# The l2 norms of an attention layer applied to its scores instead of to q and k

### What is the reference?

```python
def l2norm(t):
    return t / jnp.maximum(jnp.linalg.norm(t, axis=-1, keepdims=True), 1e-12)

def attn_layer(x, Wqkv, qs, ksc, Wo):
    q, k, v = jnp.split(x @ Wqkv, 3, -1)            # each to heads of 64
    q = l2norm(q) * qs
    k = l2norm(k) * ksc
    q = q * cos * scale + rotate_half(q) * sin * scale
    k = k * cos * inv + rotate_half(k) * sin * inv
    sim = jnp.einsum('bhwie,bhwje->bhwij', bq, bk2) * QK_SCALE      # 8.0
    sim = jnp.where(mask, -jnp.finfo(sim.dtype).max, sim)
    attn = jax.nn.softmax(sim, -1)
    out = jnp.einsum('bhwij,bhwje->bhwie', attn, bv2)
    return out @ Wo
```

### What was edited?

- The rotated q and k are no longer multiplied by their inverse norms; the scores are made from them directly. `normalise` and the tile `qk` are gone, and `rot` has four buffers.
- The sums of squares come in another shape. For q, each of eight matmuls has 128 tokens' squares as its weights and one column of ones as its moving data, so that a query's norm lands in the query's partition. For k, eight matmuls with 32 columns of ones as weights repeat each key's norm over the 32 partitions of its row. Both lie side by side, 132 columns for each head of the pair.
- The logarithm and the inverse root take one instruction each for both heads.
- `front` multiplies the scores by k's factor and takes the negated maximum. q's factor, times 8, becomes the scale, and its product with the negated maximum the bias, of the exponential. As scale and bias are one number for each partition, the exponential becomes eight of 32 columns.
- The split of the squares in every eighth step is gone.
- `weighted` alternates between the two heads instead of doing four matmuls of each.
- The queues are ordered anew on VectorE, ScalarE and GpSimd.

```diff
...
@@ -144,9 +146,10 @@
-        rot = [t.rearrange("p (r t) -> p r t", r=2) for t in (scratch[:, TOK:2 * TOK], region_h[:, 7 * TOK:8 * TOK])]
-        swp = scratch[:, 2 * TOK:3 * TOK].rearrange("p (r t) -> p r t", r=2)
-        inv = [t.rearrange("p (r t) -> p r t", r=2) for t in (region_h[:, 6 * TOK:7 * TOK], k16_inv[:, 0:TOK])]
+        rot = [t.rearrange("p (r t) -> p r t", r=2) for t in (scratch[:, TOK:2 * TOK], region_h[:, 7 * TOK:8 * TOK],
+                                                              region_h[:, 6 * TOK:7 * TOK], k16_inv[:, 0:TOK])]
+        swp = [t.rearrange("p (r t) -> p r t", r=2) for t in (scratch[:, 2 * TOK:3 * TOK], swp_odd[:, :])]
+        inv = norm[:, :].rearrange("p (r h n) -> p r h n", r=4, h=2)
@@ -154,14 +157,10 @@
-        sq_low = rounded("sq_low", "scratch", 0, TOK).rearrange("p (r t) -> p r t", r=2)
-        sq_high = [rounded("sq_high_q", "pair_gt", 0, HALF), rounded("sq_high_k", "pair_eq", 0, HALF)]
-        headsum_r = sb("headsum_r", P, dt=F32R)
         xs_high, xs_low = (rounded(n, "region_h", HP * HALF + m * TOK, TOK) for m, n in ((0, "xs_high"), (1, "xs_low")))
         QKV = 3 * INNER
         w_high, w_low = rounded("w_high", "region_b", L3W_N + FIC * HALF, QKV), rounded("w_low", "l2w", 0, QKV)
 
-        qkr = qk[:, :].rearrange("p (r q t) -> p r q t", r=2, q=2)
...
@@ -531,7 +524,7 @@
-                    pe.wait_ge(S["a_ln"], l * 2 * STEPS + 2 * (k - 1))
+                    pe.wait_ge(S["a_ln"], l * STEPS + (k - 1))
@@ -547,22 +540,26 @@
-                for q in range(2):
-                    pe.wait_ge(S["a_swp"], l * 2 * STEPS + (2 * k + q + 1))
-                    pe.wait_ge(S["a_sq"], l * 2 * STEPS + (2 * k + q + 1))
-                    b = bank(2 * (k % 2) + q)
-                    count = split_squares(l, k)
-                    if count is None:
-                        mm(b, headsum, sq[:, q, :], True, True).then_inc(S["a_ss"], 1)
-                    else:
-                        mm(b, headsum_r[:, :], sq_high[q][:, :], True, False)
-                        pe.wait_ge(S["a_sl"], (count - 1) * 2 + (q + 1))
-                        mm(b, headsum_r[:, :], sq_low[:, q, :], False, True).then_inc(S["a_ss"], 1)
+                pe.wait_ge(S["a_swp"], l * 2 * STEPS + 2 * (k + 1))
+                pe.wait_ge(S["a_sq"], l * 2 * STEPS + 2 * (k + 1))
+                key = sq[:, 1, :].rearrange("p (t b s) -> p t b s", b=RT, s=SEQ)
+                for t in range(TH):
+                    for hh in range(2):
+                        rows = slice(hh * DH, (hh + 1) * DH)
+                        mm(bank(2 * (k % 2) + hh)[:, TH * SEQ + t:TH * SEQ + t + 1], sq[rows, 0, t * P:(t + 1) * P],
+                               headsum[rows, hh * DH:hh * DH + 1], True, True, skip_group_check=True)
+                for b in range(RT):
+                    for hh in range(2):
+                        rows = slice(hh * DH, (hh + 1) * DH)
+                        m = mm(bank(2 * (k % 2) + hh, slice(b * SEQ, (b + 1) * SEQ))[:, 0:TH * SEQ]
+                           .rearrange("p (t s) -> p t s", s=SEQ),
+                           headsum[rows, hh * DH:hh * DH + SEQ], key[rows, :, b, :], True, True, skip_group_check=True)
+                m.then_inc(S["a_ss"], 1)
 
             def scores(l, k):
                 if after(l, k, 1):
-                    pe.wait_ge(S["a_sub"], l * STEPS + k)
-                pe.wait_ge(S["a_qk"], l * 2 * STEPS + 2 * (k + 1))
+                    pe.wait_ge(S["a_sm"], l * STEPS + k)
+                pe.wait_ge(S["a_rot"], l * 2 * STEPS + 2 * (k + 1))
@@ -571,7 +568,7 @@
-                                   qkr[rows, k % 2, 0, at:at + SEQ], qkr[rows, k % 2, 1, at:at + SEQ],
+                                   rot[k % 4][rows, 0, at:at + SEQ], rot[k % 4][rows, 1, at:at + SEQ],
@@ -580,8 +577,8 @@
-                for hh in range(2):
-                    for t in range(TH):
+                for t in range(TH):
+                    for hh in range(2):
@@ -815,29 +812,27 @@
-                activate(prob[:, :], srow[:, :], ACT.Exp, scale=QK_SCALE).then_inc(S["a_p"], 1)
+                for n in range(UN):
+                    cols = slice(n * SEQ, (n + 1) * SEQ)
+                    m = activate(prob[:, cols], srow[:, cols], ACT.Exp, scale=qscale[:, n:n + 1], bias=qbias[:, n:n + 1])
+                m.then_inc(S["a_p"], 1)
 
             def norm_logs(l, k):
-                for q in range(2):
-                    act.wait_ge(S["a_ss"], l * 2 * STEPS + (2 * k + q + 1))
-                    if after(l, k, 2):
-                        act.wait_ge(S["a_qk"], l * 2 * STEPS + (2 * k + q - 3))
-                    activate(inv[k % 2][:, q, :], bank(2 * (k % 2) + q), ACT.Ln, scale=2.0 ** LN_SHIFT, bias=tiny)\
-                        .then_inc(S["a_ln"], 1)
+                act.wait_ge(S["a_ss"], l * STEPS + (k + 1))
+                both = ps[:, 2 * (k % 2) * HALF:(2 * (k % 2) + 2) * HALF].rearrange("p (h n) -> p h n", h=2)
+                activate(inv[:, k % 4, :, :], both[:, :, 0:NORM_N], ACT.Ln, scale=2.0 ** LN_SHIFT, bias=tiny)\
+                    .then_inc(S["a_ln"], 1)
 
             def inverse_norms(l, k):
-                for q in range(2):
-                    act.wait_ge(S["a_ln"], l * 2 * STEPS + (2 * k + q + 1))
-                    activate(inv[k % 2][:, q, :], inv[k % 2][:, q, :], ACT.Exp, scale=-0.5, bias=lnback).then_inc(S["a_r"], 1)
+                act.wait_ge(S["a_ln"], l * STEPS + (k + 1))
+                activate(inv[:, k % 4, :, :], inv[:, k % 4, :, :], ACT.Exp, scale=-0.5, bias=lnback).then_inc(S["a_r"], 1)
 
             def squares(l, k):
                 for q in range(2):
                     b = bank(2 * (k % 2) + q)
                     act.wait_ge(S["a_pr"], l * 2 * STEPS + (2 * k + q + 1))
                     if after(l, k, 1):
-                        act.wait_ge(S["a_ss"], l * 2 * STEPS + (2 * k + q - 1))
-                    if split_squares(l, k) is not None:
-                        activate(sq_high[q][:, :], b, ACT.Square)
+                        act.wait_ge(S["a_ss"], l * STEPS + k)
@@ -872,19 +867,19 @@
-                    if after(l, k, 3):
-                        exponents(*back(l, k, 3))
                     if after(l, k, 1):
                         norm_logs(*back(l, k, 1))
                     if s == 5 and ff:
                         ln_square(fl, fj)
+                    squares(l, k)
                     if s == 6 and ff:
                         ff_gate(fl, fj, 1)
-                    squares(l, k)
                     if s == 5 and ff:
                         ln_scale(fl, fj)
                     if after(l, k, 1):
                         inverse_norms(*back(l, k, 1))
+                    if after(l, k, 3):
+                        exponents(*back(l, k, 3))
...
@@ -1208,31 +1201,27 @@
-                    if after(l, k, 1):
-                        dve.wait_ge(S["a_rot"], l * 2 * STEPS + (2 * k + q - 1))
                     if after(l, k, 2):
-                        dve.wait_ge(S["a_qk"], l * 2 * STEPS + (2 * k + q - 3))
+                        dve.wait_ge(S["a_rot"], l * 2 * STEPS + (2 * k + q - 3))
                     dve.wait_ge(S["a_sq"], l * 2 * STEPS + (2 * k + q + 1))
-                    tt(by_row(rot[k % 2][:, q, :]), by_row(b), per_pos(trig[:, q * SEQ:(q + 1) * SEQ]), ALU.mult)
-                    nc.vector.stream_shuffle(swp[:, q, :], b, SWAP).then_inc(S["a_swp"], 1)
-
-            def normalise(l, k):
-                for q in range(2):
-                    at = l * 2 * STEPS + (2 * k + q + 1)
-                    dve.wait_ge(S["a_r"], at)
-                    dve.wait_ge(S["a_rot"], at)
-                    stt(qkr[:, k % 2, q, :], inv[k % 2][:, q, :], 1.0 / L2_EPS, rot[k % 2][:, q, :], ALU.min, ALU.mult)\
-                        .then_inc(S["a_qk"], 1)
+                    tt(by_row(rot[k % 4][:, q, :]), by_row(b), per_pos(trig[:, q * SEQ:(q + 1) * SEQ]), ALU.mult)
+                    nc.vector.stream_shuffle(swp[k % 2][:, q, :], b, SWAP).then_inc(S["a_swp"], 1)
 
             def front(l, k):
-                dve.wait_ge(S["a_s"], l * STEPS + (k + 1))
-                s = ps[:, 4 * HALF:6 * HALF].rearrange("p (h n) -> p h n", h=2)[:, :, 0:TH * SEQ]\
-                    .rearrange("p h (t k) -> p h t k", k=SEQ)
-                m = smax[:, :].rearrange("p (h t) -> p h t", h=2)
-                nc.vector.tensor_reduce(m, s, AX.X, ALU.max).then_inc(S["a_mx"], 1)
-                dve.wait_ge(S["a_mx"], l * STEPS + (k + 1))
-                tt(srow[:, :].rearrange("p (h t k) -> p h t k", h=2, k=SEQ), s,
-                   m.unsqueeze(3).to_broadcast([P, 2, TH, SEQ]), ALU.subtract).then_inc(S["a_sub"], 1)
+                at = l * STEPS + (k + 1)
+                dve.wait_ge(S["a_r"], at)
+                nc.vector.tensor_scalar(qscale[:, :].rearrange("p (h t) -> p h t", h=2), inv[:, k % 4, :, TH * SEQ:NORM_N],
```

(82 more changed lines are left out.)

### What did one profiled run look like?

One profiled execution on the slowest core, in us unless ns is written; L12 is line 12 of the kernel. 1 busy time (PEld: TensorE's weight loads), 2 busy tenths in 40 slices (PEclk: granted clock), 3 DMA queues, 4 the chain that ended last, 5 costly groups with the idle time before them and its releaser, 6 DMA issues.

```text
span 1555.7 us, 31081 instructions
## 1 busy us (share of the span) xinstructions
PE 1357.8 (87%) x11592; PEld 894.8 (58%) x11592; DVE 1267.4 (81%) x2217; ACT 790.2 (51%) x1376; POOL 985.5 (63%) x775
## 2 busy tenths in 40 slices
PE   8899988699988888898888898998989888986687
PEld 4677577478765555555555555564646464554364
DVE  3654599867758999898999989898989898986387
ACT  1020465355546556565656565665655655563354
POOL 0344366578878777767676778577767776663055
PEclk9899999899999999999999999899989999998899
DMA  7010000311100000000000000000000000000000
GB/s 294 1 41 3 19 1 1 124 41 41 41 1 1 1 28 16 15 17 29 16 15 17 29 17 15 16 29 16 2 25 28 12 13 15 17 2 1 0 1 14
DMA packets 8278, 39.49 MB, mean 25 GB/s; under 512 B 1176, under 2 KB 2072, under 8 KB 7472
## 3 DMA queue, kind: packets, MB, share of 16 engines
q1 hardware_dynamic: 8112, 37.29, 6.8%
HBM read 36.77 MB, written 0.52 MB: 24 GB/s over the span
## 4 chain that ended last, share of the span: by engine, by line
DVE 47%; PE 33%; issue 12%; POOL 4%; ACT 3%; DVEq 1%; DMA 0%; POOLq 0%; ACTq 0%; SPq 0%
PE ps L323 33%; DVE qk L945 12%; DVE w L1251 8%; DVE scratch L1217 5%; DVE scratch L942 4%; POOL scratch L1395 2%; DVE smax L1232 2%; DVE rw_low L942 2%; DVE rw_high L1055 2%; DVE region_h L942 1%; DVE sden L1240 1%; DVE ghid_high L1131 1%; DVE ghid_low L942 1%; DVE region_b L1281 1%; ACT ps L724 1%
## 5 line engine op out<-in xcount | busy, mean ns | idle before, releaser
L1395 POOL TENSOR_TENSOR scratch<-scratch,trig 128x512 f32<-128x512 f32 x192 | 252.4, 1315 | 74.0 <-DVE scratch L1217 74.0
L1395 POOL TENSOR_TENSOR ghid_low<-region_h,ghid_high 128x512 fp32r<-128x512 f32 x133 | 190.2, 1452 | 119.0 <-ACT ghid_high L724 117.7
L724 ACT ACTIVATE scratch<-ps 128x512 f32<-128x512 f32 x298 | 168.9, 602 | 136.9 <-PE ps L323 102.3
L323 PE MATMUL ps<-scratch,const 128*128 128x512 f32 x360 | 176.4, 607 | 3.6 <-DVE scratch L1217 1.5
L1251 DVE STREAM_TRANSPOSE w<-probn 32x256 f32<-32x256 f32 x384 | 166.1, 433 | 10.8 <-POOL probn L1395 1.5
L724 ACT ACTIVATE region_h<-ps 128x512 f32<-128x512 f32 x144 | 87.0, 605 | 167.5 <-PE ps L323 165.7
L323 PEld LDWEIGHTS ps<-w,region_a 128*64 128x64 f32 x1536 | 138.4, 144 | 58.0 <-issue 57.3
L323 PE MATMUL ps<-w,region_a 128*64 128x128 f32 x1536 | 162.0, 291 | 6.7 <-DVE w L1251 6.7
L1395 POOL TENSOR_TENSOR probn<-prob,srec 128x256 f32<-128x256 f32 x96 | 59.6, 621 | 157.4 <-DVE srec L1243 157.4
L724 ACT ACTIVATE prob<-srow 128x256 f32<-128x256 f32 x97 | 40.4, 417 | 230.0 <-DVE srow L942 230.0
L1395 POOL TENSOR_TENSOR scratch<-scratch 128x512 f32<-128x512 f32 x96 | 136.6, 1423 | 7.5
(11 more groups left out here) (226 smaller groups left out, 3318.6 us busy)
## 6 DMA issues: line engine op xcount, KB each, us to landing
l2w<-in_l SPq DMA_DIRECT2D x24, 512.0 KB, 3.9
region_a<-in_gw SPq DMA_DIRECT2D x9, 768.0 KB, 4.3
region_b<-in_l SPq DMA_DIRECT2D x1, 4612.0 KB, 25.2
region_a<-in_ew SPq DMA_DIRECT2D x2, 2048.0 KB, 12.6
l2w<-in_l SPq DMA_DIRECT2D x6, 384.0 KB, 4.0
region_b<-in_l SPq DMA_DIRECT2D x1, 2068.0 KB, 7.7
w<-in_w SPq DMA_DIRECT2D x1, 1220.0 KB, 6.3
l2w<-in_l SPq DMA_DIRECT2D x6, 192.0 KB, 2.4
```

Of the source, the lines that this page charges most:

```text
L323: return nc.tensor.matmul(out, lhsT, rhs, start=start, stop=stop, **kw)
L724: return nc.scalar.activation(out, in_, func, **kw)
L1395: return nc.gpsimd.tensor_tensor(out, a, b, op)
```

### How fast was the old version?

| | |
|---|---|
| median of 3 runs | 1552.89 us (1546.25 to 1557.65) |
| the profiled execution | 1557.62 us, its span 1555.7 us |
| granted TensorE clock, mean | 0.949 |

### Did it help?

Change in run time: +1.0%.

| | before | after |
|---|---|---|
| median of 20 runs | 1553.34 us | 1567.40 us |
| span of the profiled execution | 1555.7 us | 1565.5 us |
| granted TensorE clock over that span | 0.949 | 0.911 |

The changed kernel takes 1.0104 times as long (95% interval 1.0082 to 1.0127). It is slower by 1%, where a gain of 4% was forecast. One of the changed kernel's runs took 4075.07 us and, like two of the ten with q's sums in the old shape further down (1552.24, the profiled one, and 1553.12 us), it counts as slow and is left out of the ratio.

The account below looks back on a forecast made before the run. VectorE was taken to pace light steps, and a chain through VectorE and feed-forward matmuls the others. Gains of 48 x 0.25 us and 48 x 1.0 us sum to 60 us, giving 1492 us, range 1445 to 1555.

Parts of the forecast that it names:

- Taking two wide products (2.42 us a step) off VectorE: Attention steps: two 128x512 products by the norms leave VectorE, which needs about 6 us and stops limiting light steps.
- the sum: Whole kernel: 48 x 0.25 us from light steps plus 48 x 1.0 us from feed-forward steps, 60 us.
- 1.0 us gained in each feed-forward step: Feed-forward steps, about 11.7 us each: held by VectorE's queue, they gain 1.0 us each, 48 times.
- 1.8 us for the exponentials: ScalarE: one 0.42 us exponential becomes eight of 32 columns needing 1.8 us, between the squares and the first values' copy.
- a full clock in the light steps: Light steps: the 7.8 us loop was summed from durations, with no term for a lower TensorE clock.
- the fixed part of about 0.2 us: ScalarE: fixed time per instruction, given by two lengths, from which the eight exponentials were put at 1.8 us.
- The loop: Light step: projection, squares' rest, inverse, exponentials, copy and signals, values and norms take 7.8 us, 0.25 less.
- the norms': TensorE: 1.88 us of norms become eight one-column and eight 128-column matmuls, overlapping in array quarters, estimated 2.0 us.
- 0.3 us for the two 128x8 operations: VectorE: added 128x8 tensor_scalar and 128x8 product take an estimated 0.3 us together, including the wait between dependent instructions.
- Alternating heads: TensorE, weighted values: alternating heads takes perhaps 0.5 us off their 1.58 us.
- The way to slower: TensorE: squares loaded unhidden as weights, norms 4 us, kernel near 1640 us; slower by over 1% given 0.11.

### Why was the prediction wrong: three small costs and a lower clock took back what VectorE gave?

**The main cause.** Taking two wide products (2.42 us a step) off VectorE was right and was done, and VectorE stopped setting the pace (47% to 22% of the chain that ended last). But the kernel became slower, 1567.4 us against 1553.3 us, because the new path runs through ScalarE's eight exponentials, whose 2.53 us hold back the copy of the values' projection out of PSUM. TensorE waits for that copy, and its clock fell where it did. With one exponential of 256 columns alone in their place, which leaves out seven of the eight factors, the kernel took 1526.8 us, 41 us less than the changed kernel and 1.8% less than the kernel before. By the intervals some 26 us of this fell into the steps without feed-forward work (8.11 to 7.39 us each), the greater part of it the returned clock. Two further costs came with the change, each measured alone: q's sums of squares as matmuls of one column (21 us) and a 128x8 product on VectorE that waits for GpSimd (24 us). They overlap: the first two together gave 46 us, not 62. The last was not run together with the others.

**What failed.** Three terms of the sum: 1.0 us gained in each feed-forward step, the largest term, where 0.1 us an interval came; 1.8 us for the exponentials, which took 2.53 us; and a full clock in the light steps, those without feed-forward work, where it was lost in nine of thirty.

**Exponentials: mechanism seen, size wrong.** The forecast put eight exponentials between the squares and the values' copy, and took 1.8 us for them from the fixed part of about 0.2 us in two instructions of other lengths. They took 2.53 us: 403 ns each, a new one every 0.30 us. The fixed part is larger when scale and bias come from a column of memory: 256 columns took 417 ns with a constant scale and 593 ns with both from memory, in the kernel with one exponential. The Trainium skill (ScalarE: Activation LUTs, "What ACT_TABLE_LOAD costs") states about 93 ns for each such operand, and 176 ns for two agrees. With the copy moved ahead of the exponentials, nothing left out, the kernel took 1547.5 us, so about half of their cost lay in what stood behind them.

**Light steps: the sum nearly right, the clock left out.** The loop was put at 7.8 us against 8.07 us before. The 8.07 us was the longest of three kinds of light interval, whose mean was 7.66 us. After the change the intervals at full clock took 7.3 us on average, the longest 8.0 us; the exponentials' 0.7 us too little and the norms' 0.5 us too much (2.0 us forecast, 1.5 us taken) nearly cancelled. The step that failed was to take the full clock as given. In the light intervals of the changed kernel's profile the clock fell to between 0.69 and 0.82 in nine of thirty, and those took 9.4 to 11.0 us; in the kernel before it stayed at 1.00 in all of them. The mean light interval grew from 7.66 to 8.11 us instead of shrinking.

With q's sums of squares made by two matmuls of 256 columns, for about the same TensorE time (and with wrong factors for q), the clock over the layers rose from 0.897 to 0.952 and light intervals fell to 7.62 us, though TensorE still waited for the copy just as long (34.4 us against 29.0 us in 600 us). So without the one-column matmuls all but one of thirty light intervals kept the full clock. They are not all of it: with them in place, one exponential alone brought all thirty light intervals back to full clock, and so did the copy moved ahead of the eight exponentials. The clock fell in more than one of thirty only in kernels with both the one-column matmuls and the wait for the copy. The wait by itself is the smaller part: with the old shape of q's sums, one exponential as well took a light interval from 7.62 to only 7.44 us. The Trainium skill (TensorE: Matmul & The Clock Gate, "A second HAM failure mode: psum-queue depth-cycling") tells of short idle times between groups of matmuls that let the clock swing; here such gaps stayed in the run whose clock came back, so gaps alone do not do it.

**Feed-forward steps: expected 1.0 us each, got 0.1 us an interval.** The forecast freed VectorE's queue of 2.42 us and charged 0.3 us for the two 128x8 operations that came in. They took 0.90 and 0.43 us on average, so VectorE's busy time fell by 1.0 us a step. The product takes 0.17 us at its shortest and 1.03 us at the median, and in all 83 of 96 cases where it took 0.50 us or more it ended about 0.02 us behind a GpSimd operation that was running when it started. With the product away the intervals bordering on the feed-forward shrank from 11.55 to 10.96 us and the kernel by 24 us. The Trainium skill (SBUF — State Buffer, "SBUF: two separate sides") states that a VectorE instruction with two inputs in SBUF waits for a running GpSimd instruction that reads SBUF, since they share a port; the ends 0.02 us apart agree. That was not in the sum at all. The removed products had met it too: the larger took 0.65 us at its shortest and 1.41 us at the median, and those over 1 us all ended 0.54 to 0.55 us behind a GpSimd operation.

**Alternating heads: right in size, less of it in the time.** 0.5 us less TensorE time a step was forecast and 0.49 us came in a step at full clock. The kernel with the heads put back took 10 us more, not the 47 us that 96 steps would make. TensorE's waits for the copy shrank there from 29.0 to 19.8 us in 600 us, and its clock was 0.935 in place of 0.897; how much each of the two took up is not shown.

**The way to slower was another one.** A slower kernel was expected only by unhidden weight loads in the norms (4 us a step, 1640 us). They took 1.5 us. What they did instead was, together with the wait for the copy, to lower the clock.

**What stays open.** What exactly in TensorE's work decides the clock was not found. Even with q's sums in the old shape and one exponential together it was only 0.81 in the interval that ends each half layer; the kernel before has an interval at 0.78 in the middle of the feed-forward. The kernel with both edits gained 2.05%, some 32 us, on the kernel before, not the 60 us forecast. What holds its intervals bordering on the feed-forward (11.10 us against 11.65 us before) beside the stalled product was not tested. Nor were the new orders of work on VectorE and GpSimd, or the dropped split of the squares, run alone. The two edits that leave nothing out, the copy ahead of the exponentials (0.998 of the time before) and no 128x8 product (0.995), were not combined.

### What carries over to other kernels?

Before a wide operation on the bottleneck is traded for many small ones elsewhere, cost the small ones by a row with the same kind of operands, and see what stands behind them in that engine's queue. An operation of eight columns is not free: the 128x8 product took 0.17 us alone and 1.03 us at the median, behind GpSimd. And a sum of TensorE's durations at full clock holds only if the new mix of matmuls keeps it, which the profile's granted clock shows step by step.

### What was not expected of the hardware?

- Sixteen records of matmuls with one moving column took 1.06 us, and as much dense work in their place raised the granted clock of the layers from 0.897 to 0.952.
- With those one-column matmuls kept, the light steps came back to full clock as soon as TensorE's wait of 1.4 us for the values' copy was gone.
- Scale and bias from memory made an activation of 256 columns 176 ns longer (417 to 593 ns).
- A 128x8 product on VectorE took between 0.17 and 1.17 us: 0.17 us in the 13 cases with no GpSimd operation running, and otherwise until about 0.02 us behind the running one's end.
- Alternating between the two halves of the output partitions shortened the eight matmuls of the weighted values from 1.58 to 1.09 us at full clock.
